# Local top-k attention on one Trainium2 core: weight sums by matmuls with ones, division behind the contexts

### Which function is being tuned?

```python
def _L1_attn_ref(x, ...):
    ...
    for h in range(NH):
        q_h = q[:, :, h, :]
        ...
        dist = jnp.sqrt(wsq.sum(-1) + 1e-08)
        dist = jnp.where(mask[None], dist, jnp.inf)
        neg, loc = jax.lax.top_k(-dist, k_act)                  # k_act = 32
        ...
        infl = jnp.exp(-topd)
        infl = infl / (infl.sum(-1, keepdims=True) + 1e-08)
        nv = v_h[batch_ix, topi]
        context = jnp.einsum('btk,btkd->btd', infl, nv)
        ...
        context = context + gate * 0.1 * (qhat @ Hm)
        outs.append(q_h * context)
    out_sparse = jnp.stack(outs, axis=2).reshape(Bv, Tv, -1)
    return out_sparse @ decoder
```

### What does the change do?

The masked multiply of DVE no longer sums the rows, and DVE computes no reciprocals. PE takes the weights as they are, and for each matmul of `contexts` makes a second one with a matrix of ones in place of the values, into a bank of its own (6), so that each channel's row of the bank holds the sum of the weights of its head. When the contexts of a batch are complete, ACT reads the sums and makes the inverse as exp(-ln(sum + 1e-8)) in two activations of 128x512; DVE multiplies the contexts by it ahead of the two additions of `gather`. POOL no longer scales the weights; it scales the queries of batches 2 to 7 one head at a time, which ACT did. PE waits for each group of four tiles instead of for the scaled batch. The decoder's products all go to bank 7, where banks 6 and 7 took turns.

```diff
--- before.py
+++ after.py
@@ -1609,12 +1609,13 @@
         hsel_2m = sb("hsel_2m", [P, NH1])
         heb_m = sb("heb_m", [P, C])
         bandb = sb("bandb", [P, 4 * WK], BF16)
-        w_sum = sb("w_sum", [P, 16])
-        w_inv = sb("w_inv", [P, 16])
+        key_ones = sb("key_ones", [P, BQ])
+        share = packs[2][:, 0:512]
         eps8 = sb("eps8", [P, 1])
         NBT = NGR // 4
         GONE = -3.0e38
         NORM_BANK = 4
+        TOTAL_BANK, DECODE_BANK = 6, 7
         FIRST_VALUES = 4
 
         def window_vector(v, chain):
@@ -1622,6 +1623,7 @@
             v.memset(eps8[:, :], 1e-8).then_inc(sem("band_ready"), 1)
             v.tensor_copy(bandb[:, :], w("band")).then_inc(sem("band_ready"), 1)
             v.tensor_tensor(w("decoder"), w("decoder"), mod[:, 1, 2, :], ALU.mult).then_inc(sem("band_ready"), 1)
+            v.memset(key_ones[:, :], 1.0).then_inc(sem("band_ready"), 1)
             layernorm_rows(v, chain, NCH - 1, hn)
             cols_ready(v, "d", 1)
             v.tensor_copy(hT[:, 0:PAD], hT[:, PAD:PAD + 1].to_broadcast([P, PAD])).then_inc(sem("hT_padded"), 1)
@@ -1704,16 +1706,11 @@
                 for i in range(16):
                     o = weight[b % 2][:, i, :]
                     if i < exact:
-                        v.scalar_tensor_tensor(o, left_all[:, i, :], 0.5 * GONE, o, ALU.is_lt, ALU.mult,
-                                               accum_out=w_sum[:, i:i + 1]).then_inc(sem("tile_summed"), 1)
+                        v.scalar_tensor_tensor(o, left_all[:, i, :], 0.5 * GONE, o, ALU.is_lt, ALU.mult)\
+                            .then_inc(sem("tile_kept"), 1)
                     else:
-                        v.scalar_tensor_tensor(o, nb[:, i, :], top8[:, i, 7:8], o, ALU.is_ge, ALU.mult,
-                                               accum_out=w_sum[:, i:i + 1]).then_inc(sem("tile_summed"), 1)
-                v.wait_ge(sem("tile_summed"), 16 * (b + 1))
-                chain(v.tensor_scalar(w_sum[:, :], w_sum[:, :], 1e-8, None, ALU.add))
-                if b > 0:
-                    v.wait_ge(sem("weights_ready"), b)
-                v.reciprocal(w_inv[:, :], w_sum[:, :]).then_inc(sem("sums_ready"), 1)
+                        v.scalar_tensor_tensor(o, nb[:, i, :], top8[:, i, 7:8], o, ALU.is_ge, ALU.mult)\
+                            .then_inc(sem("tile_kept"), 1)
                 window_out(v, chain, b)
             for b in range(NBT, NBT + 2):
                 window_out(v, chain, b)
@@ -1736,8 +1733,15 @@
             if b % 2 == 1 and 0 <= c < NCH:
                 v.wait_ge(sem("decoded"), c + 1)
                 rows = slice(4 * c, 4 * c + 4)
-                chain(v.tensor_tensor(x[:, rows, :], bank(6 + c % 2).rearrange("p (t c) -> p t c", c=C), x[:, rows, :], ALU.add))
+                chain(v.tensor_tensor(x[:, rows, :], bank(DECODE_BANK).rearrange("p (t c) -> p t c", c=C), x[:, rows, :], ALU.add))
                 layernorm_stats(v, c)
+
+        def scale_queries(g, b):
+
+            g.wait_ge(sem("near_made"), 4 * (b - 1))
+            for k in range(NH1):
+                g.tensor_scalar(scaled[:, b % 2, k, :], q_T[:, PAD + b * BATCH:PAD + (b + 1) * BATCH],
+                                hsel_2m[:, k:k + 1], None, ALU.mult).then_inc(sem("queries_scaled"), 1)
 
         def window_pool(g):
 
@@ -1753,10 +1757,8 @@
             g.wait_ge(sem("heb_scaled"), 1)
             g.tensor_tensor(heb_T[:, :], heb_T[:, :], q_T[:, PAD:TP], ALU.mult).then_inc(sem("heb_in_ready"), 1)
             for b in range(NBT):
-                nb = weight[b % 2][:, :, :]
-                g.wait_ge(sem("sums_ready"), b + 1)
-                g.tensor_tensor(nb, nb, w_inv[:, :].unsqueeze(2).to_broadcast([P, 16, WK]), ALU.mult)\
-                    .then_inc(sem("weights_ready"), 1)
+                if b + 2 < NBT:
+                    scale_queries(g, b + 2)
                 if b >= 3 and b % 2 == 1:
                     rstd_pool(g, (b - 3) // 2)
             rstd_pool(g, NCH - 1)
@@ -1764,10 +1766,12 @@
         def gather(v, chain, b):
 
             v.wait_ge(sem("contexts_made"), 4 * (b + 1))
+            v.wait_ge(sem("share_ready"), b + 1)
+            chain(v.tensor_tensor(share, bank(4 + b % 2), share, ALU.mult))
             if b == 0:
                 v.wait_ge(sem("heb_ready"), 1)
             dst = ctx_T[:, 256 * b:256 * b + 256].rearrange("p (k q) -> p k q", q=BQ)
-            src = bank(4 + b % 2).rearrange("p (k j q) -> p k j q", j=2, q=BQ)
+            src = share.rearrange("p (k j q) -> p k j q", j=2, q=BQ)
             for j in range(2):
                 v.scalar_tensor_tensor(dst, src[:, :, j, :], w("parity", j, j + 1), dst, ALU.mult, ALU.add)\
                     .then_inc(sem("contexts_used"), 1)
@@ -1807,13 +1811,13 @@
                 s.activation(query_norm[:, k % 4, (k // 4) * WK:(k // 4 + 1) * WK],
                              hsel_m[:, k:k + 1].to_broadcast([P, WK]), ACT.Copy).then_inc(sem("norm_weights_made"), 1)
             copy_values(range(FIRST_VALUES // 2, FIRST_VALUES))
-            s.wait_ge(sem("band_ready"), 3)
+            s.wait_ge(sem("band_ready"), 4)
 
             def copy_near(b):
                 for g in range(4):
                     s.wait_ge(sem("near_made"), 4 * b + g + 1)
                     if b >= 2:
-                        s.wait_ge(sem("tile_summed"), 16 * (b - 1))
+                        s.wait_ge(sem("tile_kept"), 16 * (b - 1))
                         s.wait_ge(sem("weights_turned"), 4 * (b - 2) + 4)
                     tiles = slice(4 * g, 4 * g + 4)
                     s.activation(near[:, b % 2, tiles, :].rearrange("p a b -> p (a b)"),
@@ -1842,22 +1846,19 @@
                 i = s.activation(ctx_T[:, c * CH:(c + 1) * CH], bank(4 + c), ACT.Copy)
             i.then_inc(sem("heb_ready"), 1)
 
-            def scale_queries(b):
-
-                s.wait_ge(sem("near_made"), 4 * (b - 1))
-                for k in range(NH1):
-                    s.activation(scaled[:, b % 2, k, :], q_T[:, PAD + b * BATCH:PAD + (b + 1) * BATCH], ACT.Copy,
-                                 scale=hsel_2m[:, k:k + 1]).then_inc(sem("queries_scaled"), 1)
-
             for b in range(NBT):
-                if b + 2 < NBT:
-                    scale_queries(b + 2)
                 for g in range(4):
                     k = 4 * b + g
                     s.wait_ge(sem("weights_turned"), k + 1)
                     if k >= 2:
                         s.wait_ge(sem("contexts_made"), k - 1)
                     s.activation(w_T[0:WK, k % 2, :], bank(2 + k % 2)[0:WK, :], ACT.Copy).then_inc(sem("w_T_ready"), 1)
+                s.wait_ge(sem("contexts_made"), 4 * (b + 1))
+                if b > 0:
+                    s.wait_ge(sem("contexts_used"), 2 * b)
+                s.activation(share, bank(TOTAL_BANK), ACT.Ln, bias=eps8[:, :]).then_inc(sem("totals_read"), 1)
+                s.wait_ge(sem("totals_read"), b + 1)
+                s.activation(share, share, ACT.Exp, scale=-1.0).then_inc(sem("share_ready"), 1)
                 if b + 2 < NBT:
                     copy_near(b + 2)
                     closeness(b + 2)
@@ -1899,7 +1900,7 @@
                     i.then_inc(sem("v_made"), 1)
 
             values(range(FIRST_VALUES))
-            pe.wait_ge(sem("band_ready"), 3)
+            pe.wait_ge(sem("band_ready"), 4)
             pe.wait_ge(sem("norm_weights_made"), 1 + NH1)
             pe.wait_ge(sem("q_squared"), NCH)
 
@@ -1940,11 +1941,12 @@
                 pe.wait_ge(sem("sparse_ready"), c + 1)
                 for j in range(4):
                     at = (4 * c + j) * P
-                    i = pe.matmul(bank(6 + c % 2, C, j * C), ctx_T[:, at:at + P], w("decoder"), start=True, stop=True)
+                    i = pe.matmul(bank(DECODE_BANK, C, j * C), ctx_T[:, at:at + P], w("decoder"), start=True, stop=True)
                 i.then_inc(sem("decoded"), 1)
 
             def turn_weights(k):
 
+                pe.wait_ge(sem("tile_kept"), 4 * (k + 1))
                 if k >= 2:
                     pe.wait_ge(sem("w_T_ready"), k - 1)
                 for i in range(4):
@@ -1955,11 +1957,15 @@
 
                 b, g = k // 4, k % 4
                 pe.wait_ge(sem("w_T_ready"), k + 1)
+                if g == 0 and b > 0:
+                    pe.wait_ge(sem("totals_read"), b)
                 for bl in range(2):
                     for p in range(4):
                         at = (2 * bl + p // 2) * P + (p % 2) * 64
-                        m = pe.matmul(bank(4 + b % 2, 64, (2 * g + bl) * 64)[32 * p:32 * p + 32, :],
-                                      v_win[0:WK, 2 * k + bl, 32 * p:32 * p + 32], w_T[0:WK, k % 2, at:at + 64],
+                        out, mine = slice(32 * p, 32 * p + 32), w_T[0:WK, k % 2, at:at + 64]
+                        pe.matmul(bank(4 + b % 2, 64, (2 * g + bl) * 64)[out, :], v_win[0:WK, 2 * k + bl, out], mine,
+                                  start=True, stop=True)
```

(2 more changed lines are left out.)

### Where does the old version spend its time?

The page is one execution under the profiler, slowest core; times in us unless marked ns, Lnnn a source line. Parts: engine busy times, 40 slices in busy tenths (PEclk is TensorE's granted clock), DMA queues, the critical chain, the costliest instruction groups (busy, mean ns, idle before and its releaser), DMA issues. The chain is left out here.

```text
span 1108.1 us, 16935 instructions
## 1 busy us (share of the span) xinstructions
PE 819.8 (74%) x5899; PEld 395.4 (36%) x5899; DVE 806.2 (73%) x2730; ACT 679.9 (61%) x1055; POOL 254.5 (23%) x159
## 2 busy tenths in 40 slices
PE   2754676677786687889899999998877665662676
PEld 1311232233323122222222224655665454441445
DVE  6799999998997745352323324454798999999796
ACT  7584555657566478979999993322566556551352
POOL 2035966666682000000000000000140010100100
PEclk7886998999899799999999999998888778775787
DMA  3000000000012612103000000000000000000001
GB/s 115 0 1 0 0 1 0 0 1 0 1 39 51 129 67 62 29 1 90 1 1 1 1 1 1 1 1 2 1 2 2 1 3 1 2 2 0 1 1 38
DMA packets 14283, 18.12 MB, mean 16 GB/s; under 512 B 1136, under 2 KB 13040, under 8 KB 13936
## 3 DMA queue, kind: packets, MB, share of 16 engines
q1 hardware_dynamic: 14192, 16.97, 6.3%
HBM read 12.47 MB, written 4.49 MB: 15 GB/s over the span
## 5 line engine op out<-in xcount | busy, mean ns | idle before, releaser
L1216 ACT ACTIVATE arena<-ps 128x1024 f32<-128x1024 f32 (+3 forms) x320 | 262.1, 922 | 48.7 <-PE ps L1278 32.4
L771 POOL TENSOR_TENSOR arena<-arena 128x1024 f32<-128x1024 f32 x64 | 151.9, 2374 | 79.3 <-DVE arena L459 59.0
L459 DVE TENSOR_TENSOR_SCAN arena<-ps,arena 128x512 f32<-128x512 f32 x128 | 155.0, 1253 | 5.8 <-ACT ps L550 5.4
L715 PE MATMUL ps<-arena,pack 128*128 128x512 f32 x256 | 132.9, 644 | 2.5 <-DVE arena L466 2.5
L1253 PE MATMUL ps<-arena 51*128 51x512 bf16 (+3 forms) x576 | 93.3, 362 | 24.5 <-ACT arena L1216 20.6
L550 ACT ACTIVATE ps<-arena 128x512 f32<-128x512 f32 x128 | 86.7, 689 | 36.7 <-DVE arena L459 36.3
L702 PE MATMUL ps<-arena 96*128 96x512 bf16 x128 | 42.9, 418 | 87.7 <-DVE arena L466 76.0
L1062 DVE TENSOR_TENSOR arena<-arena 128x256 f32<-128x256 f32 x128 | 51.6, 423 | 74.5 <-ACT arena L1216 73.1
L1278 PE MATMUL ps<-arena 128*32 128x512 f32 (+3 forms) x768 | 87.0, 525 | 5.8 <-DVE arena L1062 4.9
L536 ACT ACTIVATE arena<-ps 128x512 f32<-128x512 f32 x64 | 38.2, 596 | 73.4 <-PE ps L702 73.3
L466 DVE TENSOR_TENSOR arena<-arena,ps 128x1024 f32<-128x1024 f32 x64 | 78.2, 1222 | 3.6 <-PE ps L715 1.4
(11 more groups left out here) (329 smaller groups left out, 1610.9 us busy)
## 6 DMA issues: line engine op xcount, KB each, us to landing
arena<-k_parts_dram SPq DMA_DIRECT2D x48, 64.0 KB
arena<-q_parts_dram SPq DMA_DIRECT2D x36, 64.0 KB
pack<-in_pack_dram SPq DMA_DIRECT2D x1, 1600.0 KB, 16.4
q_parts_dram<-pack SPq DMA_DIRECT2D x4, 384.0 KB, 2.6
k_parts_dram<-pack SPq DMA_DIRECT2D x4, 384.0 KB, 3.4
pack<-in_pack_dram SPq DMA_DIRECT2D x1, 1238.5 KB, 5.9
out_dram<-x SPq DMA_DIRECT2D x4, 256.0 KB, 2.3
pack<-in_pack_dram SPq DMA_DIRECT2D x1, 833.5 KB, 4.6
```

The source lines that it names most:

```text
L459: v.tensor_tensor_scan(states[:, it % 2, hf, :], bank(DECAY_BANK + hf), inflow[:, it % 2, hf * TC:(hf + 1) * TC], first, ALU.mult, ALU.add ...
L715: i = pe.matmul(bank(SUM_BANK + hf), ident, read[:, it % 2, hf * TC:(hf + 1) * TC], start=False, stop=n == NST - 1)
L771: g.tensor_tensor(inflow[:, it % 2, :].rearrange("p (a t) -> p a t", a=2), du[:, :, c * TC:(c + 1) * TC], b_wide[:, it % 2, :].unsqueeze(1 ...
L1216: s.activation(probs[:, k % 4, :, q0:CH], b[:, :, q0:CH], ACT.Exp, scale=HD ** -0.5)\
```

### How long did it take before?

| | before |
|---|---|
| median of 3 runs | 1108.99 us (1105.6 to 1111.62) |
| profiled execution, its own time | 1109.69 us |
| its span in the trace | 1108.1 us |
| mean granted clock of TensorE | 0.881 of full speed |
| busy over the whole span | PE 74%, DVE 73%, ACT 61%, POOL 23% |
| DVE busy from 865 to 1015 us | 24.74, 23.14, 24.43, 24.64, 24.70, 24.31 us of each 25 us |
| PE busy in the same six stretches | 16.73, 18.03, 15.57, 15.57, 15.64, 9.95 us |
| ACT busy in the same six stretches | 13.30, 11.78, 14.53, 13.65, 13.57, 9.52 us |

### Did it help?

New time over old: 0.9969, so close to no change.

The changed kernel took 1106.91 us (median of 20 runs, 1102.16 to 1109.68), the kernel before 1110.58 us beside it. The ratio is 0.9969 with a 95% interval of 0.9957 to 0.998: about 3.4 us less. The profiled execution has a span of 1103.4 us and a mean granted clock of 0.893.

What follows compares the result with a forecast made beforehand. DVE was taken as the limit of the batch loop: 8 us less work on it, about 5.5 us of that given back, 2.5 us gained. Forecast 1106.5 us, no change within half a per cent, range 1100 to 1114 us.

Steps and rivals of the forecast that it cites:

- VectorE's work falls by 8 us: Batch loop: accumulator reads (10.5 us), additions and reciprocals (3 us) go, one product per batch (5.5 us in all) comes.
- A stall of some 3 us for the inverse in each of batches 1 to 4: VectorE would ask for the inverse at 901.5 us, but it comes at about 904 to 905.
- the 2.6 us per batch that were added up: Contexts on TensorE: the matmuls with ones add 0.65 us per group, 2.6 us per batch.
- what the moved scaling saves, 3.2 us: Way to the inverse: the queries' scaling that leaves ScalarE gives 3.2 us back.
- the longer contexts slow the ring: TensorE and ScalarE loop: slowed too, so the stall comes every batch, about 1115 us; slower by over 0.5% had chance 0.20.

### Why the forecast of the time held although its terms did not

The main cause of the measured gain: GpSimd no longer runs its product of 128x1536 in each batch, and ScalarE no longer scales queries. In the kernel before, VectorE's product of contexts and queries in batches 2, 4 and 6 met GpSimd's product and took 2.52 us instead of 0.69, 3 x 1.83 = 5.5 us; and VectorE waited 4.2 us for copied distances. With these two parts of the change alone on the kernel before (weights left undivided) it took 1104.53 us against 1111.62, ratio 0.9941, and the loop 229.6 us against 236.7. The whole change gave 0.9969 and 230.7 us.

**That VectorE's work falls by 8 us was wrong.** The prediction priced the 128 accumulator reads at their busy time, 82 ns, 10.5 us. The starts of the masked multiplies lay 0.24 us apart with the read and 0.23 us without it, as the timelines of batch 2 show, before and after (16 in 3.68 us, to the start of the multiplication by the inverse):

```profile
872.48 0.32 DVE L1710 SCALAR_TENSOR_TENSOR pack<-arena,top,pack 128x96 f32<-128x96 f32 x1
872.72 0.08 DVE L1710 DVE_READ_ACCUMULATOR pack<-arena,top,pack 128x1 f32 x1
872.72 0.31 DVE L1710 SCALAR_TENSOR_TENSOR pack<-arena,top,pack 128x96 f32<-128x96 f32 x1
```

```profile
872.22 3.75 DVE L1712 SCALAR_TENSOR_TENSOR pack<-arena,top,pack 128x96 f32<-128x96 f32 x16
875.90 0.68 DVE L1770 TENSOR_TENSOR pack<-ps,pack 128x512 f32<-128x512 f32 x1
```

With the row sums put back into the changed kernel the loop took 1.1 us more. The sums' addition and the reciprocal did go (about 0.5 us per batch), and the multiplication by the inverse costs 0.7 us and its two additions 1.00 instead of 0.91 us. From the first masked multiply to the end of the additions, batch 2 took 5.28 us before (872.48 to 877.76) and 5.44 us after (872.22 to 877.66). VectorE's own balance is slightly worse, by 0.16 us in this batch, an estimate of 1.3 us in eight. On overlap the Trainium skill says, in Perfetto Trace Analysis, section Optimizing Scalar/DVE Operations, that the data-access overhead of an instruction, about 60 ns for VectorE on SBUF, shows as about twice that in profiled latency, since the write-acknowledgement half overlaps with the next instruction. The trace agrees in kind: 314 ns busy at a distance of 240, an overlap of 74 ns.

**A stall of some 3 us for the inverse in each of batches 1 to 4: wrong in size and number.** Four such stalls would be 12 us; the prediction's sum took 5.5 us for them, and its reasons do not lead to that figure. The stall came once, in batch 1, with 1.2 us. VectorE's waits after the change and before it:

```profile
DVE pack L1770 <- ACT pack L1861: 1.2, 1, 1.2
```

```profile
DVE arena L1668 <- ACT arena L1819: 4.2, 2, 2.7
```

Three things shortened the way to the inverse. The first table load was issued right behind the last copy of transposed weights (870.06 us) and ran while TensorE finished the contexts, so that the logarithm started 0.2 us after they ended at 871.11 and the inverse was there at 873.98 us, 2.9 us behind them. VectorE asked at 875.90. Second, the scaling was out of ScalarE's way; with it put back the first stall was 5.4 us and four stalls came to 8.5 us, so the forecast of repeated stalls fits that kernel, not this one. Third, the doubled matmuls cost TensorE less than the 2.6 us per batch that were added up: the contexts of batch 1 took 5.8 us instead of 4.6, and the next point shows that this came back behind them.

The prediction also counted what the moved scaling saves, 3.2 us, once, where it comes back in each batch and adds up. From the first product of the contexts of batch 1 to that of batch 2 it is 26.2 us before and 22.5 us after; 23.3 us in the kernel before with the scaling moved and GpSimd's product cut, and 25.4 us in the kernel after with the scaling back on ScalarE. So the contexts of batch 2 were complete at 892.98 us instead of 901.42, and their inverse was there at 896.24 us, 4.3 us before VectorE asked for it at 900.49:

```profile
895.61 0.63 ACT L1861 ACTIVATE pack<-pack 128x512 f32<-128x512 f32 x1
```

**That the longer contexts slow the ring: they did not.** The ring is the work of TensorE and ScalarE that takes the contexts of a batch and then delivers the copied distances for a later one. Stretches of the kernel before, then of the kernel after (us, busy of TensorE, weight loads, VectorE, ScalarE, GpSimd, then the granted clock): first the contexts, then the first group of distances of batch 3.

```profile
870.70:875.20 4.50, 4.39 (x72) 2.95 (x72) 4.41 (x39) 1.62 (x3) 0.00 (x0) 0.50 0.02 5
...
875.30:879.30 4.00, 4.00 (x57) 2.99 (x53) 3.86 (x15) 0.00 (x0) 2.33 (x1) 0.54 0.00 0
```

```profile
865.30:871.00 5.70, 5.70 (x136) 4.56 (x136) 5.70 (x53) 2.49 (x4) 0.13 (x1) 0.52 0.00 0
...
871.10:873.40 2.30, 2.30 (x56) 1.81 (x53) 2.21 (x16) 2.26 (x4) 0.00 (x0) 1.00 0.03 7
```

Before, the first group of distances ran at a granted clock of 0.54, that is at 1.2 GHz for nearly all of it, and took 4.1 us (875.26 to 879.36); after, at 1.00 (2.4 GHz) and 2.4 us (871.05 to 873.42). Ahead of that, TensorE had been busy without a gap for 4.5 and 5.8 us, after idle stretches of 9.3 and 6.1 us. From the first product of the contexts to the end of that group it is 8.65 us before (870.71 to 879.36) and 8.19 us after (865.23 to 873.42), although the second holds twice as many products in the contexts. In batch 2 the same stretch, there with the decoder's products in it, is 10.2 us before and 8.6 after, in batch 3 7.4 and 7.9. Two more kernels bear on whether the shorter idle time or the added products did it. The table has, for the contexts of batches 1 to 4, the us from their first product to the rise of the granted clock to 1.00, read in steps of 0.2 us:

| kernel | idle ahead of the contexts | products with ones | batches 1, 2, 3, 4 |
|---|---|---|---|
| before | 9.3 us | no | 8.4, 9.4, 5.6, 8.0 |
| before, scaling moved and product cut | 6.1 us | no | 9.0, 9.6, 9.0, 9.6 |
| after | 6.1 us | yes | 5.6, 3.6, 4.6, 6.4 |
| after, scaling back on ScalarE | 9.3 us | yes | 4.0, 6.0, 6.4, 4.4 |

The mean falls from 7.9 to 5.2 us with the products at 9.3 us of idle time and from 9.3 to 5.1 us at 6.1; the shorter idle time alone did not bring the rise forward. It varies, and not every batch follows: in the kernel after with the row sums put back it was 5.6, 3.6 and 4.6 us in batches 1 to 3, but 9.8 us in batch 4. Batch 1 of the second and of the fourth kernel, from the idle stretch on:

```profile
859.70:865.70 6.00, 0.00 (x0) 0.00 (x0) 6.00 (x55) 5.96 (x6) 6.00 (x7) 0.90 0.00 0
865.80:874.70 8.90, 8.80 (x125) 6.14 (x125) 8.78 (x77) 1.58 (x3) 0.16 (x1) 0.50 0.01 3
874.80:877.00 2.20, 2.20 (x55) 1.81 (x53) 2.06 (x7) 0.87 (x2) 0.19 (x1) 1.00 0.00 0
```

```profile
866.90:876.10 9.20, 0.00 (x0) 0.00 (x0) 9.20 (x84) 9.16 (x14) 0.00 (x0) 0.66 0.00 1
876.20:880.20 4.00, 4.00 (x72) 2.96 (x72) 3.91 (x34) 0.98 (x2) 0.00 (x0) 0.51 0.00 0
880.30:882.50 2.20, 2.14 (x70) 1.69 (x69) 2.20 (x11) 2.12 (x3) 0.00 (x0) 1.00 0.03 7
```

The time from the first copied distances of batch 2 to those of batch 3 fell from 26.2 to 22.2 us, and with it both waits of VectorE for distances (2.70 and 1.49 us) went. The prediction had not counted those 4.2 us as a gain.

**What was missed altogether: GpSimd holds up VectorE.** The groups of 840 to 1040 us before and after, the same instruction, 128x512 from two tiles in SBUF:

```profile
L1731 DVE TENSOR_TENSOR hn<-hn,arena 128x512 f32<-128x512 f32 x4 | 8.2, 2062 | 0.1
```

```profile
L1728 DVE TENSOR_TENSOR hn<-hn,arena 128x512 f32<-128x512 f32 x4 | 2.8, 692 | 0.1
```

2062 ns against 692 is no matter of shape. In the timeline of the kernel before, GpSimd's product ends at 879.73 us and VectorE's at 880.28:

```profile
876.98 2.75 POOL L1758 TENSOR_TENSOR pack<-pack,w_inv 128x1536 f32<-128x1536 f32 x1 [23.97 <-DVE w_inv L1716]
...
877.76 2.52 DVE L1731 TENSOR_TENSOR hn<-hn,arena 128x512 f32<-128x512 f32 x1
```

An addition of the same size that reads one operand from PSUM, a batch later and wholly inside GpSimd's product, keeps its 0.69 us:

```profile
903.23 2.75 POOL L1758 TENSOR_TENSOR arena<-arena,w_inv 128x1536 f32<-128x1536 f32 x1 [23.50 <-DVE w_inv L1716]
...
904.01 0.69 DVE L1739 TENSOR_TENSOR x<-ps,x 128x512 f32<-128x512 f32 x1
```

With the product cut to one element the time of the held instruction was 0.69 us in all three batches and the kernel's ratio 0.9958; with a product of the old size added to the changed kernel, on data that nobody reads, the kernel took 14 us more. The Trainium skill states the rule, in SBUF — State Buffer, section Who interferes with whom: a VectorE instruction with two SBUF inputs contends with a GpSimd instruction that reads SBUF, and one with at most one such input does not, as long as it is outside the performance modes that use both ports. This case's traces agree on both halves for these two instructions (2.52 and 0.69 us).

**What the scaling on GpSimd costs.** It takes 7.2 to 8.9 us per batch, and VectorE met it in the four-bit input of batch 4, where two instructions of 0.69 us took 0.85 and 0.92. While the scaling ran, instructions with one tensor from SBUF and a factor per row were lengthened too: a `tensor_scalar` of 128x32 took 0.40 us instead of 0.18, and four of 128x128 took 1.43 instead of 1.10. With 0.10 us on the additions of the gathering this batch lost about 1.0 us. Moved alone, with the product left in place, it made the kernel no faster (ratio 1.0031, 0.9999 to 1.0063): VectorE no longer waited, arrived while the product ran, and a fold of 0.29 us took 2.12.

**The sum.** The forecast time was met by luck, by errors that cancelled: 8 us of work that was not saved, 5.5 us of stalls of which 1.2 came, and 9.7 us of hold-ups and waits (5.5 and 4.2) that went and had not been seen. Added up anew from the traces, as an estimate: 9.7 us off, and on top 1.2 us of stall, about 1.3 us of VectorE's own work and about 1.0 us of meetings with the scaling, 6.2 us less; the loop measured 6.0 us less.

Still open: the loop gained 6.0 us in the one pair of traces and the medians 3.4 us (interval 2.2 to 4.8). The stretch ahead of the loop was 1.4 us longer in the trace after; whether that belongs to the change was not tried. The earlier start of the transposes, by groups of four tiles, and the single bank for the decoder's products were not tried alone either.

### What carries over to other kernels?

Compare the mean times of instructions of one shape across lines of the kernel before: one that takes three times as long as its like is being held up, and what holds it (here a GpSimd instruction that reads SBUF beside a VectorE one with two SBUF inputs) can be worth more than trimming VectorE's own work: 5.5 us here, against about 1 us for 128 accumulator reads. Price a removed or added instruction by the distance of starts with and without it, not by its busy time. When a term shortens a loop that turns once per batch, count it in every batch. A wait that is taken away moves the next instruction forward into whatever ran beside the wait, so two parts of a change can be worth 7 us together, and 3.7 us less and 0.9 us more alone.

### What did the hardware show that was not expected?

Twice as many small matmuls in the contexts did not lengthen the way through TensorE in batches 1 and 2 (8.65 to 8.19 and 10.2 to 8.6 us to the end of the first group of distances) and lengthened it by 0.5 us in batch 3, as the clock rose to 2.4 GHz earlier (3.6 to 6.4 us behind the first product with them, 5.6 to 9.6 us without them, in batches 1 to 4 of two kernels each), and the first group of distances behind those of batch 1, which had taken 4.1 us, then took 2.4. With the row sums put back, one batch of the changed kernel took 9.8 us all the same, and a kernel that adds nothing but the products was not tried, so that they are the cause is likely and not shown. A series of eight short GpSimd instructions (0.90 us apart) held VectorE up far less than one of 2.75 us did: 0.1 to 0.3 us at a time against 1.83.
